# Sixteen row gathers issued without the waits between groups of four

## The chip, the core and the metric

The kernel runs on one core of a Trainium2 chip. A core has five engines with their own instruction streams: TensorE (PE, matmuls), VectorE (DVE), ScalarE (ACT), GpSimd (POOL) and SyncE (SP), which meet by semaphores. An instruction that starts a DMA is queued on an engine, and the transfer runs by itself and adds 16 to a semaphore when it has landed. The metric is the device time of one execution in microseconds, lower is better.

## What is computed

Two layers on x of 4 x 512 rows of 256 numbers, each an attention to 64 context rows per batch and a feed-forward net of which every row takes one expert. The change is in the last of the four parts, the second feed-forward:

```
gate_scores = xf @ gate_w.T
top1 = argmax(softmax(gate_scores))            # one of 2 experts for each of 2048 rows
h = relu(masked @ w1[e] + b1[e])               # 256 -> 1024
routing_output = (h @ w2[e] + b2[e]).sum(e)    # 1024 -> 256
shared = relu(xf @ sw1 + sb1) @ sw2 + sb2      # for every row
x = x + tanh(g_ffn[1]) * (routing_output + shared)
```

## The kernel before

The second feed-forward is `last_ffn_phase`. Work is tiled in slots or units of 256 rows (`SLOT`), 128 rows on the partitions and two such halves. Each float32 product is made of three matmuls on a high and a low part of each operand (`mm3`, lines 48 to 52).

GpSimd first scatters the normalised rows to a buffer in HBM, `xs`, sorted by expert, at the positions `pos1`. TensorE meanwhile does two shared units. Then all engines loop over the slots of expert 0 and of expert 1 (at run time there are nine in all): GpSimd loads a slot, TensorE transposes it and makes eight blocks of hidden values, ACT applies bias and ReLU (line 1866), VectorE splits the result into a high part (1913) and a low part (1915), TensorE makes the two halves of the output, VectorE adds the bias row (1965), and GpSimd stores the slot to `ys`. Four PSUM banks and four buffers `h32` form a ring between TensorE, ACT and VectorE.

Three shared units are left (`u` = 5, 6, 7 with `DONE` = 3 and `PB` = 2) for the time in which the results are brought back into the order of the rows. For these GpSimd issues sixteen indirect DMAs (line 1851), each of which gathers 128 rows of 1 KB from `ys` by the list `pos1` into one tile of `yg`, which is the buffer `x_norm`. They all count on one semaphore, `got`. They go out once the last slot has been stored and the last transpose is done. Ahead of the fifth, the ninth and the thirteenth GpSimd waits until all those before have landed:

```python
for t in range(NT):
    if t % 4 == 0 and t:
        pool.wait_ge(got, 16 * t)
```

VectorE uses the gathered rows in one place. After the hidden values of the last shared unit it waits for all sixteen (line 1971), adds them to `x` in sixteen instructions (line 1930, called at 1974), adds the last shared result (line 1926, called at 1977), and SyncE sends `x` out in four transfers (line 1820), each as its rows are complete:

```python
hidden(u - DONE + n1)
if u == UNITS - 1:
    dve.wait_ge(got, 16 * NT)
    dve.wait_ge(y_used, (UNITS - DONE - 1 + n1) * HALVES + 2)
    for t in range(NT):
        add_routed(t).then_inc(x_ok, 1)
```

A loop of the same form without waits inside stands earlier in the program, in the second attention (line 752), and one of scatters in the routing (line 1215). The order of work on each engine is the order in which the code is written.

Of the kernel before, what the change touches and what calls it, by code (L numbers as in the profile page):

```python
# [1287 lines left out]
def slots_of(nc, eng, meta, e, most):  # L1288


    word = eng.value_load(meta[0:1, bass.ds(e, 1)], min_val=0, max_val=(((E0 << BITS) + most) << BITS) + most)
    why = "the table is built with these bounds"
    n0 = nc.s_assert_within(eng.snap(word & ((1 << BITS) - 1)), 0, most - 1, skip_runtime_bounds_check_because=why)
    n1 = nc.s_assert_within(eng.snap((word >> BITS) & ((1 << BITS) - 1)), 0, most, skip_runtime_bounds_check_because=why)
    v = nc.s_assert_within(eng.snap(word >> 2 * BITS), 0, E0, skip_runtime_bounds_check_because=why)
    return n0, n1, v
# [442 lines left out]
def last_ffn_phase(nc, k, io, out):  # L1739
# [7 lines left out]
    with ctx:  # L1747
# [3 lines left out]
        def sem(name):  # L1751
            return ctx.enter_context(nc.semaphore(f"f_{name}"))
# [24 lines left out]
        def w2(f, j):  # L1777
# [13 lines left out]
        b_ld, wh_ok, wl_ok, xg_ld, y_st, got, x_ok, o_st = (  # L1791
            sem(n) for n in ("b_ld", "wh_ok", "wl_ok", "xg_ld", "y_st", "got", "x_ok", "o_st"))
# [15 lines left out]
        @block.sync  # L1808
        def _(sp):
            for n, (f, which, h) in enumerate(HALF):  # L1810

                if n >= LOADS:
                    sp.wait_ge(w_ld[n % LOADS], 16 * (n // LOADS))
                sp.dma_start(f32(parts(n)[1]), k["fw"][which, f, :, h * CH:(h + 1) * CH]).then_inc(w_ld[n % LOADS], 16)
                if n == 1:
                    sp.dma_start(b2[:].rearrange("p f d -> p (f d)"), io["fb2"]).then_inc(b_ld, 16)
            for b in range(B):

                sp.wait_ge(x_ok, (b + 1) * TB + b // (B - 1))
                sp.dma_start(out[b], k["x"][:, b * TB:(b + 1) * TB, :]).then_inc(o_st, 16)  # L1820
            sp.wait_ge(o_st, 16 * B)

        @block.gpsimd
        def _(pool):
            def slot(s):
                pool.wait_ge(gt_done, s + 1)
                pool.dma_start(xg, xs[bass.ds((s + 1) * SLOT, SLOT), :].rearrange("(t p) d -> p t d", p=P)).then_inc(xg_ld, 16)
                pool.wait_ge(y_used, HALVES * (s + PB) + HALVES + 2)
                pool.dma_start(ys[bass.ds(s * SLOT, SLOT), :].rearrange("(t p) d -> p t d", p=P), yo).then_inc(y_st, 16)

            route.pool(pool, lambda: nc.gpsimd.memset(tick[:], 0.0).then_inc(tick_ok, 1))

            pool.dma_start(ys[SLOTS1 * SLOT:(SLOTS1 + 1) * SLOT, :].rearrange("(t p) d -> p t d", p=P), yg[:, 0:HALVES, :]).then_inc(y_st, 16)
            pool.dma_start(xg, xs[0:SLOT, :].rearrange("(t p) d -> p t d", p=P)).then_inc(xg_ld, 16)
            pool.wait_ge(route.meta_ok, 2)
            for e in range(E1):
                n0, n1, _ = slots_of(nc, pool, meta, e, SLOTS1)
                with pool.If(n0 < n1):
                    with pool.Fori(n0, n1) as s:
                        slot(s)  # L1840
                pool.end_ifs()
            pool.wait_ge(y_st, n1 * 16 + 16)
            pool.wait_ge(gt_done, n1 + 1)
            pool.wait_ge(tick_ok, 1)
            nc.gpsimd.tensor_tensor(tick[:, 1:2], tick[:, 0:1], tick[:, 0:1], ALU.add).then_inc(tick_ok, 1)
            pool.wait_ge(tick_ok, 2)
            for t in range(NT):

                if t % 4 == 0 and t:
                    pool.wait_ge(got, 16 * t)  # L1850
                pool.indirect_dma_start(out=yg[:, t, :], out_offset=None, in_=ys,
                                        in_offset=bass.IndirectOffsetOnAxis(ap=k["pos1"][:, t:t + 1], axis=0)).then_inc(got, 16)

# [292 lines left out]
```

## Time and profile before

| | |
|---|---|
| runs shown | 825.63, 828.58, 828.91 us, median 828.58 |
| the profiled execution | 825.63 us, its span 824.2 us |
| TensorE busy | 670.3 us (81%) |
| VectorE busy | 524.8 us (64%) |
| ACT busy | 337.0 us (41%) |
| GpSimd busy | 209.0 us (25%) |
| granted TensorE clock, mean | 0.919 of full speed |

The profile is a record of one execution: for each instruction its engine, line, start and duration, and where the engine sat idle before it, what ended the idle time. Times count from the start of the span. The issue of an indirect DMA is a busy instruction on GpSimd (some 0.95 us); the data moves after it. "Issue" as a releaser means that the engine waited for nothing that the profile shows.

### The profile page before, as it was taken

To read this page: it belongs to the slowest core of one execution; us is meant where nothing else is said; L and a number is where in the kernel's file an instruction comes from. 1 tells how busy PE (TensorE), PEld (TensorE's weight loads), DVE (VectorE), ACT (ScalarE), POOL (GpSimd) and SP (SyncE) were. 2 spreads that over 40 slices of the span, in tenths; PEclk is the share of its full clock that TensorE was granted. 3 is DMA by queue.
4 is the path that set the end of the run, shared out by engine and by line. 5 is a ranking of instruction groups with operands and counts; after the bars stand their busy time and mean duration, and the time that the engine had idled before them with its cause. 6 is when DMAs were issued, how large, how long until landed. Compare 5 with 4: busy or idle time off the path is not lost. (4 is left out here: it accounts for less than half of the span.)

```text
span 824.2 us, 15063 instructions
## 1 busy us (share of the span) xinstructions
PE 670.3 (81%) x4947; PEld 613.4 (74%) x4948; DVE 524.8 (64%) x1322; ACT 337.0 (41%) x555; POOL 209.0 (25%) x324
## 2 busy tenths in 40 slices
PE   4898825989999989998606578677897789999996
PEld 3566525889999989998505456457797789999995
DVE  6855645777445885447557888886545675565556
ACT  7544354554334563335522544444322433343321
POOL 7533250000000000000063565550001711011161
PEclk9999956999999999999857779898998999999998
DMA  7999126655100449200141001000004411111124
GB/s 268 419 417 392 74 94 242 210 159 177 59 25 25 137 176 358 92 25 13 33 128 32 1 0 52 1 0 1 1 1 151 168 48 38 39 51 51 35 74 135
DMA packets 22997, 90.71 MB, mean 110 GB/s; under 512 B 4401, under 2 KB 8754, under 8 KB 17362
## 3 DMA queue, kind: packets, MB, share of 16 engines
q1 hardware_dynamic: 15794, 68.64, 22.4%
q0 software_dynamic: 7168, 21.63, 8.7%
q8 instruction: 18, 0.29, 0.1%
q14 instruction: 17, 0.14, 0.1%
HBM read 50.94 MB, written 45.61 MB: 117 GB/s over the span
## 5 line engine op out<-in xcount | busy, mean ns | idle before, releaser
L1469 ACT ACTIVATE e_h<-psum,e_be 128x256 f32<-128x256 f32 x144 | 67.7, 475 | 141.8 <-PE psum L52 140.2
L50 PE MATMUL psum<-e_h_hi,e_w_hi 128*128 128x256 f32 x384 | 110.2, 287 | 6.2 <-DVE e_w_lo L1560 5.5
L51 PE MATMUL psum<-e_h_lo,e_w_hi 128*128 128x256 f32 x384 | 107.9, 281 | 0.0
L52 PE MATMUL psum<-e_h_hi,e_w_lo 128*128 128x256 f32 x384 | 107.8, 281 | 0.0
L1866 ACT ACTIVATE vz<-psum,fb 128x256 f32<-128x256 f32 x112 | 52.4, 474 | 108.3 <-PE psum L52 105.0
L1552 DVE CAST e_h_hi<-e_h 128x256 fp32r<-128x256 f32 x144 | 43.5, 302 | 82.6 <-ACT e_h L1469 82.6
L50 PEld LDWEIGHTS psum<-e_h_hi,e_w_hi 128*128 128x128 f32 x384 | 72.3, 188 | 9.7 <-DVE e_w_lo L1560 8.8
L52 PEld LDWEIGHTS psum<-e_h_hi,e_w_lo 128*128 128x128 f32 x384 | 72.4, 188 | 0.0
L51 PEld LDWEIGHTS psum<-e_h_lo,e_w_hi 128*128 128x128 f32 x384 | 72.3, 188 | 0.0
L1554 DVE TENSOR_TENSOR e_h_lo<-e_h,e_h_hi 128x256 fp32r<-128x256 f32 x144 | 61.3, 426 | 4.9
L50 PE MATMUL psum<-e_gT_hi,e_w_hi 128*128 128x256 f32 x192 | 55.5, 289 | 9.4 <-DVE e_w_lo L1627 7.8
L52 PE MATMUL psum<-e_gT_hi,e_w_lo 128*128 128x256 f32 x192 | 54.7, 285 | 0.0
L51 PE MATMUL psum<-e_gT_lo,e_w_hi 128*128 128x256 f32 x192 | 54.7, 285 | 0.0
L1915 DVE TENSOR_TENSOR f_h_lo<-vz,f_h_hi 128x256 fp32r<-128x256 f32 x112 | 47.7, 426 | 3.8
L50 PEld LDWEIGHTS psum<-e_gT_hi,e_w_hi 128*128 128x128 f32 x192 | 37.1, 193 | 10.8 <-issue 10.8
L1913 DVE CAST f_h_hi<-vz 128x256 fp32r<-128x256 f32 x112 | 33.2, 297 | 17.7 <-ACT vz L1866 16.4
L763 POOL TENSOR_TENSOR s_sc<-s_sc,s_top 128x1024 f32<-128x1024 f32 x16 | 30.4, 1903 | 55.0 <-DVE s_top L904 54.9
L50 PE MATMUL psum<-kz_hi,s_qT_hi 128*128 128x256 f32 (+1 forms) x80 | 32.5, 407 | 13.8 <-DVE s_sc L898 9.8
L50 PE MATMUL psum<-f_gT_hi,f_w_hi 128*128 128x256 f32 x144 | 40.2, 279 | 0.0
L50 PE MATMUL psum<-xT_hi,sw_hi 128*128 128x256 f32 (+1 forms) x128 | 38.2, 298 | 2.5 <-issue 1.3
L51 PE MATMUL psum<-f_gT_lo,f_w_hi 128*128 128x256 f32 x144 | 40.2, 279 | 0.0
L52 PE MATMUL psum<-f_gT_hi,f_w_lo 128*128 128x256 f32 x144 | 40.2, 279 | 0.0
(410 smaller groups left out, 2129.8 us busy)
## 6 DMA issues: line engine op xcount, KB each, us to landing
xs<-zeros SPq DMA_DIRECT2D x18, 1024.0 KB
e_w_raw<-in_W SPq DMA_DIRECT2D x18, 1024.0 KB, 5.2
ys<-zeros SPq DMA_DIRECT2D x6, 1024.0 KB
ys<-e_yo POOLq DMA_DIRECT2D x14, 256.0 KB, 3.7
e_xg<-xs POOLq DMA_DIRECT2D x13, 256.0 KB, 6.8
e_w_raw<-in_W SPq DMA_DIRECT2D x6, 512.0 KB, 8.0
f_w_lo<-fw SPq DMA_DIRECT2D x6, 512.0 KB
ys<-x_norm POOLq DMA_DIRECT2D x10, 256.0 KB, 2.6
```

What stands on the lines that cost most here:

```text
L50: nc.tensor.matmul(out, wh, xh, start=start, stop=False)
L51: nc.tensor.matmul(out, wh, xl, start=False, stop=False)
L52: return nc.tensor.matmul(out, wl, xh, start=False, stop=stop)
L763: nc.gpsimd.tensor_tensor(sc[:, n % 3], sc[:, n % 3], top[:, n % 2, :, None].to_broadcast([P, HEADS, KEYS]), ALU.subtract).then_inc(sub_ok, 1)
L1469: nc.scalar.activation(h32[:, m % RING], ps[:, HIDDEN_BANKS[m % RING], 0:SLOT], ACT.Gelu, bias=be[:, m:m + 1]).then_inc(gelu_ok, 1)
L1552: nc.vector.tensor_copy(h_hi[:, m], h32[:, m % RING]).then_inc(hh_ok, 1)
L1554: nc.vector.tensor_tensor(h_lo[:, m], h32[:, m % RING], f32(h_hi[:, m]), ALU.subtract).then_inc(hl_ok, 1)
L1866: nc.scalar.activation(h32[:, m % RING], ps[:, HIDDEN_BANKS[m % RING], 0:SLOT], ACT.Relu, bias=b1[:, f * MH + m:f * MH + m + 1]).then_inc( ...
L1913: nc.vector.tensor_copy(h_hi[:, m], h32[:, m % RING]).then_inc(hh_ok, 1)
L1915: nc.vector.tensor_tensor(h_lo[:, m], h32[:, m % RING], f32(h_hi[:, m]), ALU.subtract).then_inc(hl_ok, 1)
```

## The change

The wait between the groups of four is left out. The sixteen gathers follow one another on GpSimd; the wait of VectorE for all of them stays. Nothing else differs.

```diff
             for t in range(NT):
-
-                if t % 4 == 0 and t:
-                    pool.wait_ge(got, 16 * t)
                 pool.indirect_dma_start(out=yg[:, t, :], out_offset=None, in_=ys,
                                         in_offset=bass.IndirectOffsetOnAxis(ap=k["pos1"][:, t:t + 1], axis=0)).then_inc(got, 16)
```

On GpSimd, at the end of its program, the row is this, before (-) and with the change (+). `f_tick` is a two-column scratch tile, and `f_got` the semaphore on which the gathers count.

```order
 L1845 TENSOR_TENSOR f_tick<-f_tick 128x1 [waits f_tick_ok,f_gt_done]
-L1851 DMA x_norm<-ys,pos 128x256 [waits f_tick_ok]
-L1851 DMA x_norm<-ys,pos 128x256 x3
-L1851 DMA x_norm<-ys,pos 128x256 [waits f_got]
-L1851 DMA x_norm<-ys,pos 128x256 x3
-L1851 DMA x_norm<-ys,pos 128x256 [waits f_got]
-L1851 DMA x_norm<-ys,pos 128x256 x3
-L1851 DMA x_norm<-ys,pos 128x256 [waits f_got]
-L1851 DMA x_norm<-ys,pos 128x256 x3
+L1848 DMA x_norm<-ys,pos 128x256 [waits f_tick_ok]
+L1848 DMA x_norm<-ys,pos 128x256 x15
```

Three waits for `f_got` are gone; the number and the order of the gathers are as they were, and the four other engines have the instructions that they had.

## Rows read from the trace of the kernel before

**Rows 1.** The page: the span, then busy time, share and instructions by engine.

```profile
span 824.2 us, 15063 instructions
...
PE 670.3 (81%) x4947; PEld 613.4 (74%) x4948; DVE 524.8 (64%) x1322; ACT 337.0 (41%) x555; POOL 209.0 (25%) x324
```

**Rows 2.** Chain that ended last, 795 to 825 us: start, duration, what.

```profile
809.27 2.08 another core or an unknown queue
...
813.22 6.43 DVE x_res L1930 x16
...
820.16 0.48 DVE x_res L1926
```

**Rows 3.** Waits of 700 to 825 us: total, times, longest.

```profile
POOL x_norm L1851 <- DMA x_norm<-ys,pos: 6.0, 3, 2.1
```

**Rows 4.** GpSimd in time: start, duration, instruction, idle before; groups' first and last.

```profile
784.64 1.15 POOL L1851 DMA_INDIRECT x_norm<-ys,pos  x1 [0.42 <-POOL f_tick L1845]
...
788.76 0.95 POOL L1851 DMA_INDIRECT x_norm<-ys,pos  x1 [0.30 <-issue]
791.69 0.94 POOL L1851 DMA_INDIRECT x_norm<-ys,pos  x1 [1.99 <-DMA x_norm<-ys,pos]
...
795.45 1.20 POOL L1851 DMA_INDIRECT x_norm<-ys,pos  x1 [0.30 <-issue]
798.70 1.07 POOL L1851 DMA_INDIRECT x_norm<-ys,pos  x1 [2.05 <-DMA x_norm<-ys,pos]
...
802.65 0.94 POOL L1851 DMA_INDIRECT x_norm<-ys,pos  x1 [0.30 <-issue]
805.57 0.95 POOL L1851 DMA_INDIRECT x_norm<-ys,pos  x1 [1.98 <-DMA x_norm<-ys,pos]
...
809.46 1.09 POOL L1851 DMA_INDIRECT x_norm<-ys,pos  x1 [0.30 <-issue]
```

**Rows 5.** GpSimd in time: line 752's first and last gather, one scatter of line 1215.

```profile
416.72 1.52 POOL L752 DMA_INDIRECT x_norm<-ys,pos  x1 [11.48 <-POOLq L1304]
...
436.26 1.77 POOL L752 DMA_INDIRECT x_norm<-ys,pos  x1 [0.30 <-issue]
...
656.50 2.01 POOL L1215 DMA_INDIRECT xs<-x_norm,pos  x1 [0.30 <-issue]
```

**Rows 6.** VectorE in time, 780 to 825 us.

```profile
780.06 0.42 DVE L1965 TENSOR_TENSOR x_norm<-psum,ctx_raw 128x256 f32<-128x256 f32 x1 [2.40 <-PE psum L52]
...
786.60 0.42 DVE L1915 TENSOR_TENSOR f_h_lo<-vz,f_h_hi 128x256 fp32r<-128x256 f32 x1
...
791.42 0.48 DVE L1926 SCALAR_TENSOR_TENSOR x_res<-psum,tg,x_res 128x256 f32<-128x256 f32 x1 [1.20 <-PE psum L52]
...
800.31 0.42 DVE L1915 TENSOR_TENSOR f_h_lo<-vz,f_h_hi 128x256 fp32r<-128x256 f32 x1
...
804.54 0.48 DVE L1926 SCALAR_TENSOR_TENSOR x_res<-psum,tg,x_res 128x256 f32<-128x256 f32 x1 [2.62 <-PE psum L52]
...
812.87 0.43 DVE L1915 TENSOR_TENSOR f_h_lo<-vz,f_h_hi 128x256 fp32r<-128x256 f32 x1
```

**Rows 7.** ACT (ScalarE) in time, 780 to 825 us.

```profile
780.78 0.47 ACT L1866 ACTIVATE vz<-psum,fb 128x256 f32<-128x256 f32 x1 [5.78 <-PE psum L52]
...
792.12 0.47 ACT L1866 ACTIVATE vz<-psum,fb 128x256 f32<-128x256 f32 x1 [5.88 <-PE psum L52]
...
797.49 1.57 ACT L1866 ACTIVATE vz<-psum,fb 128x256 f32<-128x256 f32 x4 [2.44 <-PE psum L52]
804.86 0.47 ACT L1866 ACTIVATE vz<-psum,fb 128x256 f32<-128x256 f32 x1 [5.81 <-PE psum L52]
...
811.38 0.84 ACT L1866 ACTIVATE vz<-psum,fb 128x256 f32<-128x256 f32 x2 [1.73 <-remote]
```

**Rows 8.** DMA queues, 811.1 to 811.4 us: packets, MB, share of 16 engines.

```profile
q14 instruction: 1, 0.01, 13.8%
```

**Rows 9.** Busy by engine, 810 to 812 us; then PEclk, DMA share, GB/s.

```profile
810.00:812.00 2.00, 1.87 (x16) 1.67 (x15) 0.54 (x2) 0.62 (x2) 0.55 (x1) 1.00 0.36 107
```

## The prediction

> **What bounds the kernel now.** I read the page first, for the share of each engine: TensorE is busy 81% of an 824.2 us span [rows 1], so most of the kernel is its matmuls, and an edit on GpSimd (POOL) counts only where TensorE and VectorE come to wait for it. The edit touches one place, the sixteen gathers near the end, so the second view is the chain of work that ended last, cut to the last 30 us [rows 2]. Its last links are ACT's ReLUs and VectorE's splits of the last unit, the sixteen adds of line 1930 (one piece of 6.43 us from 813.22), the two adds of the last shared result, and then the output transfer: the last add ends at 820.64 and the span at 824.2. No gather stands in that chain. The reader is to see what does stand there ahead of ACT: 2.08 us from 809.27 that are put down to another core or an unknown queue.
>
> The third view is the waits: GpSimd sat 6.0 us in three waits for its own gathers [rows 3]. These are what the edit removes. The fourth is GpSimd in order of time [rows 4]: gathers go out in four groups of four. The groups run 784.64 to 789.71, 791.69 to 796.65, 798.70 to 803.59 and 805.57 to 810.55, and the pauses between them are 1.98, 2.05 and 1.98 us. Within a group the pause is 0.30.
>
> **The queue's own gain.** Each of three pauses of about 2.0 us becomes one of 0.30: 6.01 less 0.90 is 5.11 us. The four groups take 5.07 + 4.96 + 4.89 + 4.98 = 19.90 us, so with three short pauses the last gather is issued by 784.64 + 19.90 + 0.90 = 805.44, not 810.55. That a row of sixteen runs at this pace is shown elsewhere in the same trace: line 752 issues sixteen of the same gathers with no wait for one another, from 416.72 to 438.03, 21.3 us [rows 5] against the 20.8 computed here. That is also the bound for the pace: 0.5 us more than computed.
>
> **What of it lies on the path: nothing directly.** Only VectorE waits for the gathers, once, with a wait for all sixteen ahead of line 1930. When does the last one land? A pause between groups is the time from the end of an issue to a landing seen by GpSimd, 1.98 to 2.05 us [rows 4]; so the last lands by 810.55 + 2.05 = 812.60. VectorE ends its last split of the hidden rows at 812.87 + 0.43 = 813.30 and line 1930 begins at 813.22 (adjacent pieces overlap a little in these records) [rows 2, 6]. The data was there 0.6 us before VectorE asked. Landing at 805.44 + 2.05 = 807.49 instead makes the spare 5.7 us and moves no start. So the first term is 0. It is not below 0 unless VectorE's own arrival moves: had it come more than 0.6 us earlier in the kernel before, the wait would have bound.
>
> **Does VectorE's arrival move?** This is the unknown term, and the trace shows why it need not be zero. In the unit of ACT's 780.78, in which the gathers had barely begun, from ACT's first ReLU to VectorE's last split is 786.60 + 0.42 - 780.78 = 6.24 us [rows 6, 7]. In the next, 792.12 to 800.73, it is 8.61; in the last, 804.86 to 813.30, it is 8.44. So two units are late by 2.37 and 2.20 us. In both ACT sits: until 797.49, when it runs four ReLUs back to back, so their inputs had been ready, and until 811.38, when it runs two [rows 7]. Since TensorE had delivered, the releaser named in such a row is not the cause. The unit in the middle also holds TensorE up: the second shared result of each unit is added at 780.06 (a routed one), 791.42 and 804.54 [rows 6], so one period is 11.36 us and the next 13.12, 1.76 longer. In the last unit TensorE's loss does not matter as long as VectorE's sixteen adds end later than TensorE does.
>
> Both late units lie under gathers, and the last one's sit is ended, to 0.1 us, by a packet of an instruction queue that is moved between 811.1 and 811.4 [rows 8]. My reading: ACT waits for its own instructions, and that fetch is late while gathers write their 128 rows each. With the change the last gather lands at about 807.5, and the two late places of the last unit (ACT's sit up to 811.38 and what was late just ahead of it) come after that. The bounds: from below, all of the last unit's 2.20 us goes and the end comes 2.20 earlier; from above, none. I take 2.20, since the place would be free of gathers from 807.5 on and the unit of 780.78 is the nearest row for a unit with little beside it. The middle unit stays as it was: at 792 to 797.5 gathers are in flight with the change too. The wait for all gathers, which would then have bound at 812.60 if the groups had been kept, is what the change takes away; VectorE begins line 1930 at 811.0.
>
> By the Trainium skill, "SBUF — State Buffer", section "Who interferes with whom", ACT never waits on another engine and a DMA does not contend with a compute engine, so gathers by themselves would not hold ACT; by that the term would be 0, as in rival 1. The Trainium skill, "Runtime: NRT & Kernel Launch", section "Instruction fetch mechanics", say that instructions are refilled by DMA in blocks and that a taken branch out of the window forces such a fetch before execution goes on; the trace agrees in so far as an instruction packet ends where ACT resumes.
>
> **The sum.** 0 + (-2.20) = -2.2 us on an execution of 825.63 us whose span is 824.2: 823.4. That profiled run is the lowest of the three shown (825.63, 828.58, 828.91); against their median of 828.58 the same step gives 826.4 us, which is the number I predict. One measurement of this kernel can tell about 0.5%, 4.1 us, from no change, and the whole edit is under that.
>
> **The rivals.**
> 1. *No effect* (0, 828.6 us). The late places belong to ACT's own instruction stream (where its blocks and its loop's end fall), not to the gathers. For it: in the 2 us around the last sit the DMA engines are busy to 0.36 only [rows 9], so a fetch should find them free. Against it: the unit of 780.78 ran the same instructions without such a sit. Here too belongs that the change does not do what it says: the queue for gathers could fill and hold GpSimd by itself, as a scatter of 2.01 us in an unbroken row may show, where a gather takes 0.94 to 1.20 [rows 4, 5]; then the pauses come back in another form, again at no cost, since VectorE has 0.6 us to spare.
> 2. *All lateness goes* (-4.0, 824.6 us). Gathers in flight all the time are no worse than gathers in groups, and the middle unit's 1.76 us goes as well as the last's 2.20. Or, in executions slower than the profiled one, the wait for all gathers did bind, and up to 5.1 us of it is released: 823.5. For it: the three runs spread by 3.3 us, so something at this scale differs between them.
> 3. *Slower* (+1.8, 830.3 us). With no pauses, more gathers are in flight at any time, and the fetches queue behind them: the middle unit, at 792 to 797.5, now meets the seventh to eleventh gather without a pause, where before a pause lay at its start. If ACT then sits twice there, as it did once, TensorE loses another 1.76 us, and this is on the path, as VectorE's last unit starts only when TensorE gets there. It decides from about 0.6 us of lateness in the middle unit: there 2.37 us of lateness cost TensorE 1.76, and the rest was covered. It is set against the last unit's gain, so it needs two such sits (3.5 - 2.2 = +1.3) or one with no gain (+1.8). A price over 4.1 us would need three.
>
> **How the numbers follow.** Forecast 0.40, rival 1 0.32, rival 2 0.14, rival 3 0.14. The likeliest is 826.4. Around each stands some 1.6 us by which a median of such runs can fall on either side, half of the 3.3 us between the three shown. The range from 823.3 to 830.0 holds the forecast and rival 1, the most of rival 2 and half of rival 3. Faster by over 0.5% means under 824.4: rival 2 gives about half its chance, the forecast a tenth of its own: 0.11. Slower by over 0.5% means over 832.7, only the far end of rival 3: 0.04. Within: 0.85.
>
> **What would show it.** In the profile of the changed kernel: GpSimd's sixteen gathers at pauses of 0.30 and the last ending near 805.4 (right) or single ones of 2 us among them (the queue filled). Line 1930 begins behind VectorE's last split with no idle time (right; it would be wrong if a gather stood just before it). The last unit from ACT's first ReLU to VectorE's last split in 6.2 us (forecast) or 8.4 (rival 1). The period from the add at 791.42 to the next of its kind: 13.1 (as before), 11.4 (rival 2) or 14.9 (rival 3). The prediction is wrong if the chain before line 1930 changes its kind, or if the time moves by more than 4 us either way.

## The result and the profile after

The changed kernel takes 840.96 us (median of four, 840.08 to 844.6) where the kernel before takes 827.94: the ratio is 1.0157, with a 95% interval of 1.0122 to 1.0193. It is slower by 13 us, where 2 us less were forecast. The profiled execution is one of 842.84 us. Its page:

```profile
span 841.4 us, 15063 instructions
...
PE 673.5 (80%) x4947; PEld 618.4 (73%) x4948; DVE 523.6 (62%) x1322; ACT 337.0 (40%) x555; POOL 207.0 (25%) x324
```

The same number of instructions, and TensorE is busy 3 us longer in a span 17 us longer. Of these 17, 6.1 lie ahead of the gathers, in code that is the same (the last add of a routed slot is at 786.17 here and 780.06 before [rows 6]); the first gather starts anywhere from 784.39 to 792.25 in the executions profiled for this document. The rest lies behind. GpSimd in order of time, the first and the last gather:

```profile
790.76 1.10 POOL L1848 DMA_INDIRECT x_norm<-ys,pos  x1 [0.46 <-POOL f_tick L1845]
...
809.81 0.95 POOL L1848 DMA_INDIRECT x_norm<-ys,pos  x1 [0.30 <-issue]
```

This is what the prediction computed: 19.05 us from the first to the last start, at 1.25 to 1.40 us from one to the next and 0.30 between, with no pause [rows 4]. None of the sixteen was held up, so the queue did not fill. VectorE in order of time, from the last routed slot to the end:

```profile
786.17 0.42 DVE L1962 TENSOR_TENSOR x_norm<-psum,ctx_raw 128x256 f32<-128x256 f32 x1 [2.40 <-PE psum L52]
...
795.04 0.48 DVE L1923 SCALAR_TENSOR_TENSOR x_res<-psum,tg,x_res 128x256 f32<-128x256 f32 x1 [1.96 <-PE psum L52]
804.33 0.48 DVE L1923 SCALAR_TENSOR_TENSOR x_res<-psum,tg,x_res 128x256 f32<-128x256 f32 x1 [8.81 <-remote]
808.38 0.29 DVE L1910 CAST f_h_hi<-vz 128x256 fp32r<-128x256 f32 x1 [3.56 <-issue]
...
823.62 0.48 DVE L1923 SCALAR_TENSOR_TENSOR x_res<-psum,tg,x_res 128x256 f32<-128x256 f32 x1 [2.34 <-PE psum L52]
...
830.09 0.42 DVE L1912 TENSOR_TENSOR f_h_lo<-vz,f_h_hi 128x256 fp32r<-128x256 f32 x1
830.43 6.42 DVE L1927 SCALAR_TENSOR_TENSOR x_res<-x_norm,tg,x_res 128x256 f32<-128x256 f32 x16
```

Line 1927 here is line 1930 of before, and 1923 is 1926. The sixteen adds begin at 830.43 directly behind the last split, as forecast, and the last unit takes 830.51 - 824.32 = 6.19 us from ACT's first ReLU, where it took 8.44 [rows 6, 7]; 6.2 was the forecast. But the adds of the second shared result of the two units, at 791.42 and 804.54 before, are at 804.33 and 823.62: from the last routed slot to the second of them it is 37.45 us, not 24.48. That is 12.97 us more, and the last unit gives 1.9 of it back up to the end of the span. ACT, in the same stretch:

```profile
786.88 0.47 ACT L1863 ACTIVATE vz<-psum,fb 128x256 f32<-128x256 f32 x1 [5.77 <-PE psum L52]
...
807.87 0.47 ACT L1863 ACTIVATE vz<-psum,fb 128x256 f32<-128x256 f32 x1 [15.59 <-remote]
813.49 1.56 ACT L1863 ACTIVATE vz<-psum,fb 128x256 f32<-128x256 f32 x4 [5.14 <-remote]
...
824.32 0.47 ACT L1863 ACTIVATE vz<-psum,fb 128x256 f32<-128x256 f32 x1 [5.88 <-PE psum L52]
```

ACT sits for 15.6 us (5.9 of them are usual between two units [rows 7]) and then for 5.1. The chain that ended last goes through both:

```profile
792.15 15.69 another core or an unknown queue
...
807.97 5.50 another core or an unknown queue
...
830.43 6.43 DVE x_res L1927 x16
```

Whose work did ACT and VectorE miss? TensorE in order of time has the answer:

```profile
797.14 0.28 PE L52 MATMUL psum<-kz_hi,f_h_lo 128*128 128x256 f32 x1
797.26 0.28 PE L50 MATMUL psum<-xT_hi,sw_hi 128*128 x1
...
800.76 0.38 PE L51 MATMUL psum<-xT_lo,sw_hi 128*128 x1 [0.44 <-issue]
800.98 0.28 PE L52 MATMUL psum<-xT_hi,sw_lo 128*128 x1
808.40 0.58 PE L50 MATMUL psum<-xT_hi,sw_hi 128*128 x1 [7.14 <-issue]
...
814.01 0.58 PE L50 MATMUL psum<-xT_hi,sw_hi 128*128 x1 [3.97 <-ACT vz L1863]
814.39 0.41 PE L51 MATMUL psum<-xT_lo,sw_hi 128*128 x1
```

The second result of the first of these units is finished with the matmul of 797.14 + 0.28 = 797.42; VectorE adds it at 804.33. The first block of hidden values of the next unit is finished with the matmul that ends near 798.1 (six matmuls from 797.26); ACT takes it at 807.87. The next three are finished by 801.3; ACT takes the second at 813.49, and four in a row, so their inputs were there together. In the other direction nothing is late: ACT's ReLU ends at 807.87 + 0.47 = 808.34, TensorE starts the block that it frees at 808.40 and VectorE its split at 808.38, with gathers in flight. So what is held is TensorE's signals to the others, for 7, 10 and over 12 us.

The trace bears this out in a second record, the times at which each semaphore is raised. TensorE's semaphore for a finished block of hidden values is raised 0.01 to 0.02 us after the end of the matmul in the unit ahead of the gathers, at 807.85 for the block that ended at 798.12, and at 813.46, 813.54 and 813.62 for those that ended at 798.83, 799.59 and 801.26; its semaphore for the second result, whose matmul ended at 797.42, is raised at 804.31. Each reader starts 0.02 or 0.03 us after the semaphore that it waits for. So the readers are not at fault: the raising itself is late. The record has gaps in this stretch, but none of these times is missing. TensorE itself stalls once in the middle of a product (0.44 us ahead of 800.76), where it waits for no semaphore.

TensorE's standstill has a second price. Its granted clock fell from 1.00 to 0.50 (the lower level, 1.2 GHz) at 803.8, while it idled for 7.14 us, and rose again at 817.4. The matmuls of this unit follow one another at 0.21 us from 808.77 on, where it is 0.12 before 799. The eighteen from 814.01 to the start of the second layer at 817.77 take 3.76 us and would take 2.1 at the earlier pace; by that estimate up to 1.6 of the 12.97 us are the clock's.

The transfers of 795 to 825 us, by queue:

```profile
## 3 DMA queue, kind: packets, MB, share of 16 engines
q0 software_dynamic: 672, 1.84, 20.3%
```

No packet of an instruction queue is among them, so no fetch ends these sits. In the changed kernel the packet of that queue (q14 in [rows 8]) moves after 828, with no sit beside it, so its place at the end of ACT's sit in the kernel before was most likely a coincidence.

### The profile page after: what moved, and what is told of

It reads as the page before. It is cut to its first block and busy times, and to the rows that moved or that the text cites. A ratio compares the mean times of both kernels' runs of the same rounds, so it can differ in the third digit from the quotient of the medians.

```text
span 841.4 us, 15063 instructions
## 1 busy us (share of the span) xinstructions
PE 673.5 (80%) x4947; PEld 618.4 (73%) x4948; DVE 523.6 (62%) x1322; ACT 337.0 (40%) x555; POOL 207.0 (25%) x324
## 5 line engine op out<-in xcount | busy, mean ns | idle before, releaser
L50 PE MATMUL psum<-kz_hi,s_qT_hi 128*128 128x256 f32 (+1 forms) x80 | 31.0, 388 | 14.9 <-DVE s_sc L898 11.0
```

Of the source, the lines that this page charges most:

```text
L50: nc.tensor.matmul(out, wh, xh, start=start, stop=False)
```

## The experiments

The theories that run through them: **A**, what the others miss gets through only when the gathers drain; **B**, bytes moved (in the expectation of e1_groups8 the letter stands for a fixed delay by each gather); **F**, instruction fetch; **R**, each gather occupies something that TensorE's signals need for nearly the distance at which gathers follow one another. Other letters are explained in the expectation that uses them. The table has the timed kernels except the four at the end of this section (f2, e11, f3, g1), with the distance between gathers (first start to last, by 15, in the profile, pauses included) and ACT's longest idle time in the last units, less the usual 5.9 us where it falls between two units. The median of the kernel before was 827.55 to 828.98 in the comparisons.

| kernel | distance, us | median, us | ratio to before (95%) | ACT idle beyond the usual, us |
|---|---|---|---|---|
| before | 1.65 | 828 | 1 | 2.4 |
| after | 1.27 | 840.96 | 1.0157 (1.0122 to 1.0193) | 9.7 |
| e1_groups8 | 1.39 | 832.5 | 1.0052 (1.0022 to 1.0083) | 4.3 |
| e2_tick_gaps | 1.44 | 827.79 | 1.0001 (0.9976 to 1.0025) | 1.7 |
| e4_act_unrolled | 1.27 | 843.38 | 1.0177 (1.0131 to 1.0223) | 15.5 |
| e6_spaced | 1.48 | 828.66 | 1.0005 (0.9982 to 1.0028) | 1.1 |
| e7_two_in_flight | 1.54 | 827.09 | 0.9983 (0.9962 to 1.0004) | 1.0 |
| e8_every_second | 1.37 | 838.4 | 1.0138 (1.0115 to 1.0162) | 3.8 |
| f1_tiny_op | 1.27 | 842.31 | 1.0161 (1.0115 to 1.0208) | 15.3 |
| e10_short_rows | 1.27 | 840.65 | 1.015 (1.0126 to 1.0174) | 15.5 |
| e3_plain | 0.53 | 825.55 | 0.9947 (0.9918 to 0.9977) | none |
| e5_plain_slow | 1.1 | 825.27 | 0.9979 (0.9957 to 1.0001) | none |
| e9_24_gathers | 1.27 | 853.51 | 1.0301 (1.0269 to 1.0334) | 15.4 |

**One pause instead of three (e1_groups8).**

```diff
-                if t % 4 == 0 and t:
+                if t == 8:
                     pool.wait_ge(got, 16 * t)
```

> One wait is kept, ahead of the ninth gather: two unbroken rows of eight. Theory A (instruction fetches do not get through while gathers are issued one behind the other, and get through once those in flight have landed): ACT, which asks for instructions near the first gathers, resumes at the pause after the eighth gather, some 10 us after the first instead of 17; the time lies between the two kernels, 831 to 838 us. Theory B (each gather in flight delays a fetch by a fixed amount, whatever the pauses): about as the changed kernel, 840. Theory C (the loss is a matter of where the code lies, not of the gathers): 841 or 828, but no place between.

Measured 832.5 us, between the two; the profiled execution is the longest of ten, 837.27. GpSimd and ACT in order of time:

```profile
796.53 0.95 POOL L1851 DMA_INDIRECT x_norm<-ys,pos  x1 [0.30 <-issue]
799.48 0.94 POOL L1851 DMA_INDIRECT x_norm<-ys,pos  x1 [2.00 <-DMA x_norm<-ys,pos]
```

```profile
799.20 2.18 ACT L1866 ACTIVATE vz<-psum,fb 128x256 f32<-128x256 f32 x5 [10.20 <-remote]
...
810.93 0.47 ACT L1866 ACTIVATE vz<-psum,fb 128x256 f32<-128x256 f32 x1 [3.77 <-remote]
```

ACT sits for 10.2 us and resumes at 799.20, in the pause of 797.48 to 799.48, and runs five ReLUs: the pause lets the signals through. C falls, and so does the fixed delay by each gather, as the number of gathers is unchanged.

**Gaps without a wait for gathers (e2_tick_gaps).** The counter `ticks` starts at 2 ahead of the loop.

```diff
                 if t % 4 == 0 and t:
-                    pool.wait_ge(got, 16 * t)
+                    for _ in range(3):
+                        ticks += 1
+                        nc.gpsimd.tensor_tensor(tick[:, 1:2], tick[:, 0:1], tick[:, 0:1], ALU.add).then_inc(tick_ok, 1)
+                        pool.wait_ge(tick_ok, ticks)
```

> No wait for a gather; between the groups of four GpSimd runs three linked additions on its two-column scratch tile, about 0.7 us each, so that the stream has gaps of some 2.1 us that depend on no landing. Theory A (what the other engines miss gets through only when the stream of gathers pauses): as the kernel before, 825 to 831 us, no idle time of ACT above 3 us in the last two units. Theory D (it is the wait on a landing, not the gap, that matters, or GpSimd's being busy with anything): 838 us or more.

A first form with twelve memsets in each gap (e2_memset_pause) could not be built, since its extra tile did not fit into the on-chip memory. This one measured 827.79 us: a wait on landings is not needed, and that GpSimd is busy with something else does no harm, so D falls. The additions took less than I had put down, so the gap was 1.03 us and not 2.1, half the time that a landing takes, as GpSimd in order of time shows:

```profile
789.22 0.95 POOL L1855 DMA_INDIRECT x_norm<-ys,pos  x1 [0.30 <-issue]
790.18 0.74 POOL L1853 TENSOR_TENSOR f_tick<-f_tick 128x1 f32<-128x1 f32 x3
791.20 0.96 POOL L1855 DMA_INDIRECT x_norm<-ys,pos  x1 [0.27 <-POOL f_tick L1853]
```

Inside the next group of four, whose gathers start at 791.20 to 795.11, ACT gets its blocks with single sits of 1.0 us:

```profile
794.80 0.47 ACT L1870 ACTIVATE vz<-psum,fb 128x256 f32<-128x256 f32 x1 [1.00 <-PE psum L52]
```

**Plain DMAs (e3_plain, e5_plain_slow).** The rows that come back are consecutive ones, not the right ones; e5 has a linked addition behind each.

```diff
-                pool.indirect_dma_start(out=yg[:, t, :], out_offset=None, in_=ys, ...
+                pool.dma_start(yg[:, t, :], ys[t * P:(t + 1) * P, :]).then_inc(got, 16)
```

> The sixteen gathers are replaced by sixteen plain DMAs of the same size from consecutive rows, on the same queue, without waits; the rows that come back are not the right ones. They are issued in about 0.7 us each, so the row is some 4 us shorter. Theory A in the form that it is the unbroken stream on this queue: a stall of 10 to 14 us again, 836 to 841 us. Theory E (it is the indirect form: descriptors of single rows): 824 to 828 us, no stall over 2 us.

> Sixteen plain DMAs of the same size in place of the gathers (the rows that come back are not the right ones), each followed by one linked addition, so that they leave at the gathers' own distance of about 1.25 us for 20 us. Theory E (the indirect form is the cause): no sit over 2 us, 823 to 828 us, as with the short row of plain ones. Theory H (any unbroken stream that lasts beyond some 9 us does it, and the short row of plain ones had ended before): a sit of 8 to 15 us in ACT again, 836 to 841 us.

Both medians lie under the kernel before (825.55 and 825.27 us), e3 clearly and e5 just within the noise. ACT's only waits over 0.5 us in the last units are the ones for TensorE's second layer, e3 and then e5:

```profile
796.06 0.48 ACT L1862 ACTIVATE vz<-psum,fb 128x256 f32<-128x256 f32 x1 [5.88 <-PE psum L52]
...
807.36 0.47 ACT L1862 ACTIVATE vz<-psum,fb 128x256 f32<-128x256 f32 x1 [5.89 <-PE psum L52]
```

```profile
794.62 0.48 ACT L1867 ACTIVATE vz<-psum,fb 128x256 f32<-128x256 f32 x1 [5.88 <-PE psum L52]
...
805.92 0.47 ACT L1867 ACTIVATE vz<-psum,fb 128x256 f32<-128x256 f32 x1 [5.89 <-PE psum L52]
```

The same bytes in 8.5 us, and then in some 17 us, hold nothing; H falls. TensorE's semaphore for a block is raised 0.01 to 0.02 us after the matmul's end all through both rows. So it is the indirect form, and neither the bytes nor how long the row lasts. These two also suggest what the sits of the kernel before cost: their medians are 2.8 and 2.7 us under it. This is an estimate, as their rows also land earlier.

**ACT's loop written out (e4_act_unrolled).**

```diff
-            with act.Fori(DONE + PB, UNITS) as u:
+            for u in range(DONE + PB, UNITS):
                 hidden(u + n1 - DONE, E1)
```

> As the changed kernel, but ACT's loop over the last three shared units is written out three times instead of run as a loop. Theory F (ACT's stall is the fetch that its jump back needs): ACT's wait of 15.6 us ahead of the second unit is gone, 828 to 832 us, and only VectorE, which has no loop there, stalls. Theory A with fetches of any kind: ACT still has to fetch in the same stretch, for its code is longer now, and the time stays at 836 to 845.

Measured 843.38 us; ACT has no jump back and sits 21.4 us. F falls in the form of the jump, and in any form by the transfers shown above.

```profile
813.00 1.57 ACT L1863 ACTIVATE vz<-psum,fb 128x256 f32<-128x256 f32 x4 [21.38 <-remote]
```

**Distance (e6_spaced, e8_every_second, e7_two_in_flight, f1_tiny_op).** The first puts one linked addition behind each gather, the second behind every other one; the third makes each gather wait for the one two places ahead; the fourth puts a memset of one column, not linked, behind each. "Linked" means that GpSimd waits for the addition before it goes on. The edit of the third, beside the kernel before (VectorE then waits for both semaphores):

```diff
-                if t % 4 == 0 and t:
-                    pool.wait_ge(got, 16 * t)
+                if t >= 2:
+                    pool.wait_ge(pair[t % 2], 16 * (t // 2))
-                pool.indirect_dma_start(...).then_inc(got, 16)
+                pool.indirect_dma_start(...).then_inc(pair[t % 2], 16)
```

> All sixteen gathers, with one linked addition behind each: the distance grows from 1.25 to about 1.9 us, and GpSimd is done some 11 us later than in the changed kernel, near 816 to 820 of the span. If the rate of gathers is what holds the others (theory R), there is no long sit; the last landing then binds and the time is 828 to 833 us. If it takes a drained queue (theory A), each gather still starts before the one ahead has landed, the sits stay, and the time is 838 us or more.

> Gathers count on two semaphores in turn, and each waits for the one two places ahead: never more than two are in flight, and the queue never drains. The distance should be about 1.5 us, the last landing near 810. Theory A (a drained queue is needed): sits of 8 us and more, 836 to 845 us. Theory Q (it is the number in flight): no sit over 2.5 us, 823 to 829 us, which would beat the kernel before or equal it.

> A linked addition behind every second gather only: distances of 1.25 and 1.46 us in turn. Theory R (TensorE's signals to ACT and VectorE get through only in what a gather leaves free of its time, and at 1.25 us almost nothing is left): half the room of the evenly spaced kernel, so single sits of 2 to 4 us and 828 to 834 us. Theory A (a drained queue or a pause of 2 us is needed, and the evenly spaced kernel was luck of its timing): long sits again, 837 to 843.

> The sixteen gathers without waits, with one memset of a single column behind each, with nothing linked: GpSimd does something else between two gathers, but the distance hardly grows (to at most 1.3 us). Theory T (it is time that counts: a gather keeps something busy for over 1.25 us, and TensorE's signals get what is left of the distance): long sits, 836 to 843 us. Theory U (it is a break in the row of gathers on GpSimd, of any length): like the evenly spaced kernel, 826 to 830 us.

At 1.48 us apart (1.46 for most) the cost is gone (828.66, 1.0005), though each gather starts before the one ahead has landed: A falls. My size of the addition was wrong again (0.2 us, not 0.65), which made this a finer test than meant. ACT has single sits of 1.0 us, e6:

```profile
793.50 0.48 ACT L1868 ACTIVATE vz<-psum,fb 128x256 f32<-128x256 f32 x1 [6.59 <-PE psum L52]
...
795.75 0.47 ACT L1868 ACTIVATE vz<-psum,fb 128x256 f32<-128x256 f32 x1 [1.00 <-PE psum L52]
...
797.99 0.48 ACT L1868 ACTIVATE vz<-psum,fb 128x256 f32<-128x256 f32 x1 [1.01 <-PE psum L52]
```

In e7 (827.09 us) GpSimd waits about 0.6 us ahead of most gathers for the landing of the one two places ahead, and the queue never drains. This fits R and also Q, the number in flight; e10_short_rows below tells them apart.

e8, at 1.25 and 1.46 in turn, was expected at 828 to 834 by R and came out at 838.4, inside what A gave, though its sits are the single ones of 2 to 4 us that R named. (The profiled execution is the shortest of five, 834.77.) Half the room does not give half the gain: ACT's ReLUs come 2.9 us apart, about one for two gathers, as if only the longer distance let one through.

```profile
794.68 0.47 ACT L1869 ACTIVATE vz<-psum,fb 128x256 f32<-128x256 f32 x1 [8.70 <-PE psum L52]
797.57 0.47 ACT L1869 ACTIVATE vz<-psum,fb 128x256 f32<-128x256 f32 x1 [2.42 <-PE psum L52]
800.46 0.47 ACT L1869 ACTIVATE vz<-psum,fb 128x256 f32<-128x256 f32 x1 [2.42 <-PE psum L52]
```

And f1 (842.31 us) has a memset between any two gathers at an unchanged distance, and all of the cost; GpSimd:

```profile
799.13 0.95 POOL L1848 DMA_INDIRECT x_norm<-ys,pos  x1 [0.19 <-issue]
800.08 0.11 POOL L1850 MEMSET w_raw<- 128x1 f32 x1
```

So a break in the row of gathers is not enough, and U falls. This memset is not waited for, so f1 alone does not tell the added time from GpSimd's waiting. The number of such waits is not what counts: e8 has eight, each with 0.2 us, and keeps nearly 11 us of cost; e2 has three gaps of 1.03 to 1.15 us and keeps none. No kernel has the longer distance without any wait of GpSimd, so that the time alone does it is likely and not shown.

R stands in this form: in a long row at about 1.25 us apart almost no signal of TensorE gets through, at 1.46 about one per gather. It does not start with the first gather. In the changed kernel TensorE's signals are on time up to 792 and 0.4 us late for a matmul that ended at 794.60, shortly before the fourth gather starts; in e2 a group of four at the same 1.25 us costs single sits of 1.0 to 1.7. Something builds up over the row, and what it is was not found.

**More gathers, less data (e9_24_gathers, e10_short_rows).** e9 gathers eight tiles more, into a buffer that nothing reads (VectorE waits for these too ahead of its adds); e10 gathers rows of 128 bytes (what comes back is not the right data).

```diff
+            for t in range(8):
+                pool.indirect_dma_start(out=k["w_raw"][:, t // 2, t % 2, :], out_offset=None, in_=ys, ...).then_inc(extra, 16)
```

```diff
-                pool.indirect_dma_start(out=yg[:, t, :], out_offset=None, in_=ys,
+                pool.indirect_dma_start(out=yg[:, t, 0:32], out_offset=None, in_=ys.rearrange("r (a d) -> (r a) d", d=32),
```

> Eight more gathers of the same rows go ahead of the sixteen, into a buffer that nothing reads, all 24 without a wait: 30 us of unbroken gathers instead of 20. Theory R: the signals are held as long as the row of gathers lasts, so ACT's sits end 10 us later and the time is 849 to 854 us (the last landing, near 822 of the span, is not what binds). Theory S (a hold of a fixed size, set off once, some 9 and 5 us): 841 to 844 us.

> The sixteen gathers without waits, but each row is 128 bytes instead of 1 KB (what comes back is not the right data): an eighth of the bytes with the same number of rows and the same work of issuing. Theory W (the work of making and fetching the descriptors of an indirect DMA holds the signals): long sits as before, 838 to 843 us. Theory B (the moved bytes do it): no sit over 2 us, 823 to 828 us.

e9 takes 853.51 us, 12.5 more than the changed kernel, for 10 us more of gathers. S, a hold of fixed size, falls: the hold lasts as long as the row does. ACT in e9 gets one block at 815.08 and the next at 825.60, 1.8 us after the last gather has landed (823.8 in the trace's record of that semaphore; its issue ended at 822.3):

```profile
815.08 0.47 ACT L1867 ACTIVATE vz<-psum,fb 128x256 f32<-128x256 f32 x1 [21.30 <-remote]
825.60 0.47 ACT L1867 ACTIVATE vz<-psum,fb 128x256 f32<-128x256 f32 x1 [10.05 <-remote]
```

e10 takes 840.65 us with an eighth of the bytes, and ACT sits 21.4 us. B falls; what counts is the number of rows or of indirect DMAs. Q falls with it: the last gather of e10 starts at 809.66 and its last packet ends at 811.76, so no more than two gathers are in flight at 1.25 us apart, as in e7, and the whole cost is there.

```profile
813.55 1.57 ACT L1863 ACTIVATE vz<-psum,fb 128x256 f32<-128x256 f32 x4 [21.38 <-remote]
```

**Scatters (f2_scatters_spaced).** The kernel before, with a linked addition behind each scatter of line 1215.

> The kernel before, with one linked addition behind each of the sixteen scatters of the routing (line 1215), which go out unbroken at 1.27 us beside the second of the two first shared units. If scatters hold TensorE's signals as gathers do (theory R carried over), ACT's waits of 0.9 to 1.7 us in 649 to 658 shrink, and the time falls by 1 to 4 us, to 824 to 827, unless the scatters' own end, 3 to 4 us later, takes it back. If they do not: 828 to 832.

Measured 833.67 us, 1.0065 (1.0040 to 1.0090): slower, outside every range of the expectation. The sits went, the gain did not come. The scatters were not at 1.27 us as I had put down: a distance near that holds between six pairs of neighbours, and the mean is 1.53, which may be why the kernel before has no long sit here. In the kernel before ACT has four waits of 0.75 to 1.68 us beside the scatters, of which two:

```profile
652.84 0.47 ACT L1866 ACTIVATE vz<-psum,fb 128x256 f32<-128x256 f32 x1 [1.46 <-PE psum L52]
655.00 0.47 ACT L1866 ACTIVATE vz<-psum,fb 128x256 f32<-128x256 f32 x1 [1.68 <-PE psum L52]
```

With spaced scatters none of them is left, but the transposition of the first slot, which waits for the scatters, comes at 677.39 instead of 668.95, after a wait of 19.68 us. The row lasts 31.3 us and not 24.1: nine of the sixteen issues took 1.2 us or more, and six of the additions took 0.96 to 0.99 us, not 0.20. The expectation had put the scatters' end only 3 to 4 us later:

```profile
650.55 0.47 ACT L1871 ACTIVATE vz<-psum,fb 128x256 f32<-128x256 f32 x1 [7.12 <-PE psum L52]
...
677.39 0.60 ACT L1877 ACTIVATE f_gT_hi<-psum 128x512 fp32r<-128x512 f32 x1 [19.68 <-PE psum L1992]
```

**Versions meant to beat both (e11_early_adds, f3_before_early, g1_two_early).** Each group of four has semaphores of its own. `routed(b)`, a new helper of VectorE, waits for group `b` and adds its four tiles. The first eight tiles are added in the unit before the last, the other eight where all sixteen were; the edit of VectorE (the helper and the semaphores left out):

```diff
                 if u == UNITS - 1:
-                    dve.wait_ge(got, 16 * NT)
                     dve.wait_ge(y_used, (UNITS - DONE - 1 + n1) * HALVES + 2)
-                    for t in range(NT):
-                        add_routed(t).then_inc(x_ok, 1)
+                    routed(2)
+                    routed(3)
                     dve.wait_ge(x_ok, NT)
                 for t in range(HALVES):
+                    if u == UNITS - 2:
+                        routed(t)
                     add_shared(u - DONE + n1, t, k["x"][:, u * HALVES + t, :])
```

> A version meant to beat both: gathers evenly spaced by one linked addition, each group of four on a semaphore of its own, and VectorE adds the first eight gathered tiles in the unit before the last, where it waits for TensorE; only eight adds are left at the end. By theory R no sit over 1 us or so. The last stretch of VectorE falls from 6.4 + 0.9 us to about 3.2 + 2, and the first half of the output leaves earlier: 2 to 3 us under the kernel before, 824 to 826.5 us. If the adds delay the last unit's hidden values instead, 827 to 829.

> The kernel before with its groups of four and their waits, but a semaphore for each group, and VectorE adds the first eight gathered tiles in the unit before the last; eight adds are left at the end. The evenly spaced version of this lost its gain to single sits of 1 us in the unit before the last. Here: 1.5 to 3 us under the kernel before, 825 to 826.5 us; no gain if VectorE's adds in the unit before the last delay the last unit.

> Two gathers in flight at most (as in the version with two semaphores in turn) together with the early adds of the first eight tiles. In the version with groups of four and early adds the last four adds waited 1.9 us for the last landing, since the groups take 28 us in all; two in flight take about 24. If the sits of TensorE's signals stay near 1 us each, the last landing no longer binds: 822.5 to 825 us. If more single sits take it back, 825 to 827, no better than the groups of four with early adds.

With gathers spaced by an addition (e11) it gained nothing (828.94 us, 1.0005, 0.9977 to 1.0034), where 824 to 826.5 were expected. With the groups of four (f3) it takes 825.14 us, 0.9963 (0.9942 to 0.9983); the last four adds now wait 1.94 us for the last landing:

```profile
816.46 1.67 DVE L1931 SCALAR_TENSOR_TENSOR x_res<-x_norm,tg,x_res 128x256 f32<-128x256 f32 x4 [1.94 <-DMA x_norm<-ys,pos]
```

With two gathers in flight (g1) it takes 823.41 us (821.11 to 825.67), 0.9930 (0.9908 to 0.9952), 5.6 us under the kernel before. VectorE in that kernel, four adds a time, in the longest of its six executions:

```profile
804.11 1.67 DVE L1931 SCALAR_TENSOR_TENSOR x_res<-x_norm,tg,x_res 128x256 f32<-128x256 f32 x4
...
818.00 1.67 DVE L1931 SCALAR_TENSOR_TENSOR x_res<-x_norm,tg,x_res 128x256 f32<-128x256 f32 x4 [1.51 <-DMA x_norm<-ys,pos]
```

## Why the prediction was wrong

- *The queue's own gain* was right: three pauses gone, 19.05 us from first to last start.
- *Nothing directly on the path* was right: the gathers bound before neither kernel's sixteen adds.
- *The last unit's 2.20 us* was right in size, and in part by luck: 8.44 us became 6.19, since no gather was left beside it. It was expected to start with gathers still in flight until 807.5, and to lose what came after them. In fact it started at 824.32, 12 us behind the last landing, because of the loss that had not been foreseen.
- *"The middle unit stays as it was: at 792 to 797.5 gathers are in flight with the change too"* is the step that failed: a term put at nothing. It took gathers in flight as one condition, the same in groups and in a row. The runs show that a row of indirect DMAs holds TensorE's signals for as long as it lasts (15.6 and 5.1 us here, 21.3 and 10.1 with eight more), and that a pause lets them out. The two units took 12.97 us more, up to 1.6 of them by TensorE's lower clock. The period between the second shared results of the two is 19.29 us, where the longest that was named was 14.9.
- *"Since TensorE had delivered, the releaser named in such a row is not the cause"* led there. The product was finished, but the signal was late, and the signal was what ACT waited for. With that reading the lateness looked like ACT's own.
- *Rival 3* had the sign, the place and a part of the mechanism (no pauses, so what waits stays behind the gathers), but was priced by the one sit that the trace showed, 1.76 us each, and called three of them the limit. The sits before were short because a pause ended each, as its own rows show: ACT resumes at 797.49, in the pause from 796.65 to 798.70, and at 811.38, behind the last issue, which ended at 810.55 [rows 4, 7]. The bound from above should have been the length of the row, some 20 us, less what TensorE can do ahead of the others with four banks.
- *The reading as an instruction fetch* was wrong. By the Trainium skill, "Runtime: NRT & Kernel Launch", section "Instruction fetch mechanics", a taken branch can force such a fetch; here no packet of that kind was moved during the long sits, and with the jump taken away the loss was still there (843.38 us). The rule of the Trainium skill, "SBUF — State Buffer", section "Who interferes with whom", that a DMA does not contend with a compute engine, would have given no loss; for plain DMAs the runs agree (e3, e5), for indirect ones TensorE's signals came late and the time went up by 13 us.
- The chance of slower by over 0.5%, 0.04, was far too low: a wait whose sole visible effect was idle time of an engine off the path was still doing something.

## What to carry to other kernels

Do not take out a pause in a row of indirect DMAs because the engine that issues them is idle in it: look at who waits for TensorE while they run, and at whether each late wait ends in a pause. Here gathers some 1.5 us apart, each waiting for the one two places ahead, cost nothing beside matmuls whose results others wait for, and the gain came with using early what had landed. Spacing pays only where nothing waits for the row's own end: the spaced scatters made the kernel slower. When a trace shows a small stall that is ended by a pause, its bound without the pause may be the whole row, not the stall.

## What the runs showed of the hardware

- Sixteen gathers of 128 rows at 1.27 us apart delay TensorE's signals to ACT and VectorE by 7 to over 12 us; at 1.46 us apart by about 1.0; sixteen plain DMAs of the same size at 0.53 and at 1.1 us apart by nothing seen. Signals of ACT to TensorE and VectorE arrive within 0.06 us in the same stretch.
- The delay is in the raising of the semaphore: the trace records it 9.7 us after the end of the matmul (798.12 to 807.85), and the reader starts 0.02 us later.
- It does not depend on the bytes (128 or 1024 a row), needs no more than two gathers in flight, and is not lifted by an operation of 0.11 us on GpSimd between gathers.
- Beside the scatters of line 1215 ACT has waits of the same kind, 0.75 to 1.68 us; with spaced scatters they are gone.
- In 7.14 us of idle time TensorE's granted clock fell to 0.50, and its matmuls were 0.21 us apart instead of 0.12 until it rose at 817.4.
- What the gathers and these signals share was not found, nor what builds up over the first gathers of a row. Two things were not tested by themselves: a longer distance without a wait of GpSimd, and the number of rows apart from the number of DMAs.
